# Embedding-bag kernel: the middle of three row pieces of each table rounded by VectorE

### What does this kernel compute?

```python
dense_x = _mlp(dense_features, d_w1, d_b1, d_w2, d_b2)            # 2048 x 512 -> 64
pooled = jax.vmap(lambda tbl, idx:                                 # 26 tables of 12500 x 64 f32
                  jnp.take(tbl, idx, axis=0).sum(axis=1))(emb_tables, sparse_features)  # bags of 50
emb_x = jnp.transpose(pooled, (1, 0, 2)).reshape(B, -1)
features = jnp.concatenate([dense_x, emb_x], axis=1)
logits = _mlp(features, o_w1, o_b1, o_w2, o_b2)                    # 1728 -> 512 -> 1
```

### Which lines change?

The rounding of piece 1 of each table, of the pieces 0, 1 and 2 that are split, moves from ScalarE's program to VectorE's. There it stands directly in front of the subtraction that takes the same piece's rest, as a `tensor_copy` of the same 128x1792 values, with its own semaphore, which the subtraction waits for. Pieces 0 and 2 stay with ScalarE.

```diff
+DVE_ROUNDED = (1,)
...
+        piece_rounded_dve = sem("piece_rounded_dve")
...
                 while pieces < NS * SPLITS and piece_due(split_piece(pieces)) <= i + ACT_LEAD:
-                    round_piece(pieces)
+                    if pieces % SPLITS not in DVE_ROUNDED:
+                        round_piece(pieces)
                     pieces += 1
...
             for n in range(pieces, NS * SPLITS):
-                round_piece(n)
+                if n % SPLITS not in DVE_ROUNDED:
+                    round_piece(n)
...
-            def take_rest(n):
+            def round_piece(n):
 
                 m = split_piece(n)
                 first, rows = rows_of(m)
-                dve.wait_ge(piece_rounded, n + 1)
+                dve.wait_ge(piece_loaded[m % PIECES], 16 * (m // PIECES + 1))
+                if n >= RING:
+                    dve.wait_ge(rows_summed, blocks_through(split_piece(n - RING)))
+                dve.tensor_copy(planes[:, n % RING, 0:rows, 0, :].bitcast(F32R), raw[:, first:first + rows, :]) \
+                    .then_inc(piece_rounded_dve, 1)
+
+            def take_rest(n):
+
+                m = split_piece(n)
+                first, rows = rows_of(m)
+                t, q = divmod(n, SPLITS)
+                if q in DVE_ROUNDED:
+                    round_piece(n)
+                    dve.wait_ge(piece_rounded_dve, len(DVE_ROUNDED) * t + DVE_ROUNDED.index(q) + 1)
+                else:
+                    dve.wait_ge(piece_rounded, (SPLITS - len(DVE_ROUNDED)) * t + len([p for p in range(q) if p not in DVE_ROUNDED]) + 1)
                 dve.tensor_tensor(planes[:, n % RING, 0:rows, 1, :].bitcast(F32R), raw[:, first:first + rows, :],
                                   planes[:, n % RING, 0:rows, 0, :], ALU.subtract) \
                     .then_inc(piece_split, 1)
```

### What did one profiled run look like?

One profiled execution on the slowest core, in us unless ns is written; L12 is line 12 of the kernel. 1 busy time (PEld: TensorE's weight loads), 2 busy tenths in 40 slices (PEclk: granted clock), 3 DMA queues, 4 the chain that ended last, 5 costly groups with the idle time before them and its releaser, 6 DMA issues.

```text
span 693.9 us, 15104 instructions; the slowest of 8 cores (688.2 to 693.9 us)
## 1 busy us (share of the span) xinstructions
PE 607.2 (88%) x5990; PEld 488.8 (70%) x5990; DVE 634.8 (91%) x414; ACT 652.0 (94%) x491; POOL 459.3 (66%) x213
## 2 busy tenths in 40 slices
PE   1878899899899989998998999989989999998986
PEld 1667767668677677686676777776766777766764
DVE  8888999998999999989999999899999999999922
ACT  3989999999999999999999999899999999999960
POOL 7888989888899898988998988988960000000000
PEclk9989999999999999999999999999999999999999
DMA  5283654635555455356555445464463344442500
GB/s 168 76 240 80 209 132 110 179 131 150 153 158 138 119 150 173 95 157 172 136 141 162 145 134 162 89 211 118 113 181 120 115 132 159 136 148 79 176 29 0
DMA packets 45654, 95.03 MB, mean 137 GB/s; under 512 B 26711, under 2 KB 28609, under 8 KB 45586
## 3 DMA queue, kind: packets, MB, share of 16 engines
q1 hardware_dynamic: 19410, 85.69, 36.3%
q0 software_dynamic: 24368, 6.67, 9.8%
q10 hardware_dynamic: 1808, 1.71, 1.0%
HBM read 94.04 MB, written 0.00 MB: 136 GB/s over the span
## 4 chain that ended last, share of the span: by engine, by line
ACT 46%; PE 35%; issue 17%; DVE 1%; DMA 1%; ACTq 0%; DVEq 0%
ACT counts L562 34%; PE acc L414 15%; PE slots L392 11%; ACT planes L532 10%; PE hidden L461 4%; PE acc L418 3%; PE turned L446 1%; ACT feat_t L543 1%; PE hidden L429 1%; DMA idx<-pair_idx 1%; DVE hot_high L606 0%; PE hidden L474 0%; DVE planes L632 0%; DVE high L590 0%; DVE hot_high L667 0%
## 5 line engine op out<-in xcount | busy, mean ns | idle before, releaser
L562 ACT ACTIVATE counts<-slots 128x1568 fp32r<-128x1568 uint8 x384 | 549.1, 1598 | 13.7 <-PE slots L392 13.2
L374 POOL DMA_INDIRECT bag_part<-tables,bag_idx_sb x200 | 450.5, 2252 | 54.6 <-issue 52.1
L414 PE MATMUL acc<-counts,planes 128*128 128x256 f32 x2016 | 314.5, 297 | 2.9 <-ACT feat_t L543 2.2
L392 PE MATMUL slots<-hot_low,hot_high 115*128 115x98 bf16 x3072 | 209.2, 210 | 77.7 <-ACT counts L562 62.1
L392 PEld LDWEIGHTS slots<-hot_low,hot_high 115*128 115x128 bf16 x3072 | 160.2, 98 | 163.5 <-issue 141.9
L414 PEld LDWEIGHTS acc<-counts,planes 128*128 128x128 f32 x2016 | 261.4, 191 | 5.2 <-issue 5.2
L606 DVE TENSOR_TENSOR hot_high<-iota,high 114x4096 bf16<-114x4096 uint16 x96 | 219.6, 2287 | 0.0
L606 DVE TENSOR_TENSOR hot_low<-iota,low 114x3136 bf16<-114x3136 uint16 x96 | 171.8, 1790 | 15.9 <-PE slots L392 14.6
L632 DVE TENSOR_TENSOR planes<-raw,planes 128x1792 fp32r<-128x1792 f32 x72 | 145.9, 2026 | 19.3 <-ACT planes L532 17.2
L532 ACT ACTIVATE planes<-raw 128x1792 fp32r<-128x1792 f32 x72 | 130.9, 1818 | 7.2 <-PE acc L414 7.2
L625 DVE TENSOR_SCALAR hot_low<-hot_low 50x3136 bf16<-50x3136 bf16 x96 | 93.8, 977 | 10.2
(11 more groups left out here) (30 smaller groups left out, 31.9 us busy)
## 6 DMA issues: line engine op xcount, KB each, us to landing
raw<-tables SPq DMA_DIRECT2D x72, 896.0 KB, 5.4
raw<-tables SPq DMA_DIRECT2D x24, 448.0 KB, 3.4
w<-ow_counted SPq DMA_DIRECT2D x24, 256.0 KB, 2.7
bag_part<-tables,bag_idx_sb POOLq DMA_INDIRECT x200
idx<-pair_idx SPq DMA_DIRECT2D x12, 114.0 KB
raw<-dw_t ACTq DMA_DIRECT2D x1, 1024.0 KB, 8.7
w<-dense_t ACTq DMA_DIRECT2D x1, 512.0 KB, 6.3
w<-ow_gathered SPq DMA_DIRECT2D x4, 128.0 KB, 2.8
```

What stands on the lines that cost most here:

```text
L374: pool.indirect_dma_start(bag_part[:, set_of(m), j * D:(j + 1) * D], None, all_rows, bass.IndirectOffsetOnAxis(ap=bag_idx[:, n:n + 1], axi ...
L392: last = pe.matmul(slots[:, step % SLOTS, i * STRIDE:i * STRIDE + LOW], hot_high[0:K1, r % HOTS, pair // 2, :, pair % 2], hot_low[0:K1, r ...
L414: mm = pe.matmul(acc[:, 0:NB], planes[:, split % RING, first + r, :, :].rearrange("p s d -> p (s d)").bitcast(F32R), counted_row(t, a, r). ...
L562: act.activation(stored(t, k).bitcast(F32R).rearrange("p a r (i s) -> p a r i s", s=2), src, ACT.Copy) \
```

### How fast was the old version?

| what | before |
|---|---|
| time, median of 3 | 693.7 us |
| the profiled execution's own time | 695.48 us |
| its span, slowest core | 693.9 us (the others 688.2 to 692.2) |
| ScalarE (ACT) busy | 652.0 us, 94% of the span |
| VectorE (DVE) busy | 634.8 us, 91% |
| TensorE matmuls (PE) busy | 607.2 us, 88% |
| GpSimd (POOL) busy | 459.3 us, 66%, none after about 470 us |
| chain that ended last | ACT 46%, PE 35%, issue 17%, DVE 1% |
| granted TensorE clock | 0.99 of full speed |

### What happened to the run time?

Slower: a run takes 2.0% more time than it did.

The changed kernel takes 707.5 us (median of 4 runs, 707.40 to 707.63) beside 693.7 us: 1.0199 times the time before, 95% interval 1.0179 to 1.0219, so 13.8 us slower. Its profiled execution took 707.5 us with a span of 705.9 us on core 0. Times and ratios here leave out the runs that a lower granted clock of one die slowed clearly: one of the kernel before (714.6 us), one of four of the changed kernel with a shortened turning (713.4 us), and four of ten with the copy left out (711.6 to 716.1 us).

What follows compares the result with a forecast made beforehand. ScalarE was taken to set the pace, VectorE right behind; with the copy VectorE needs 26.66 + 1.1 + 0.1 = 27.85 us a table against 27.3, over about 23 tables 12.5 us more: 706 us, range 698 to 718.

Steps and rivals of the forecast that it cites:

- Who bounds the kernel before: Long middle of the run: ScalarE is busier, with 46% of the chain; VectorE is right behind at 26.66 us a table.
- ScalarE falls well below 26 us a table: ScalarE, each table: losing one rounding of 1.82 us takes it well below 26 us, so it stops setting the pace.
- What VectorE has to spare: VectorE, each table: 26.66 us of own work against a 27.3 us average leaves some 0.6 us.
- Over about 23 tables that is 12.5 us: Whole run: the pace going from 27.3 to 27.85 us a table adds 12.5 us, giving 706 us.
- The price of the copy: VectorE's added copy: 7.2 KB at the one-source scaling's 6.4 KB a partition and us take 1.1 us, an estimate.
- The 0.10 us of its hand-over: VectorE, between copy and subtraction: the subtraction waits for the copy's end, adding 0.1 us a table.
- The rival in which the copy runs at the subtraction's pace: VectorE's copy takes 2.03 us, a table 28.8 us, the kernel about 728 us; no chance of its own given.
- the one in which it takes 0.55 us: VectorE's copy passes elements, not bytes, at the scaling's rate: 0.55 us; part of the way to about 692 us.
- ScalarE's slack cannot buy this back: Each table after the change: ScalarE's freed time recovers none of VectorE's added work, because VectorE then always has work.
- The new pace, 27.85 us: VectorE, each table after the change: 26.66 + 1.1 + 0.1 = 27.85 us, up from 27.3 us.
- The strongest way to the other side: Copy 0.55 us, most of the 0.10 us hidden, VectorE about 27.2 us a table: about 692 us; faster had chance 0.05.

### Why was the prediction right?

The forecast was 706 us in a range of 698 to 718 us; measured were 707.5 us. The main cause of the 13.8 us is that VectorE gets 1.29 us more work in every table (a copy of 1.19 us and a gap of 0.10 us behind it), while before it had only 0.37 us to spare in an ordinary table (26.93 us, of which its own work is 26.56) and ScalarE, which was relieved, had been the engine without a gap. With the copy left out again and ScalarE's relief kept, an ordinary table falls from 27.86 to 26.56 us; with ScalarE's work put back and the copy kept, the table stays at 27.86 us and the kernel takes 708.3 us.

- Who bounds the kernel before: right. ScalarE was busy for 70.00 us of a stretch of 70 us, and VectorE was close behind: it needs 26.56 us a table without any copy, for which the prediction had 26.66 us (it took off the 0.17 us of a wait as recorded; without a wait VectorE's next instruction starts some 0.08 us before the recorded end of the last, so the wait cost about 0.25 us). With ScalarE relieved and no copy on VectorE the table went from 26.93 to 26.56 us, which shows that ScalarE had set the pace.
- "ScalarE falls well below 26 us a table" and stops setting the pace: the second half is right, the first was put too strongly. ScalarE was busy for 25.71 us in an ordinary table of the changed kernel, 1.2 us less than before and not 1.82 us.
- What VectorE has to spare: the 0.6 us were a mean over unlike tables. It had 0.37 us in an ordinary table (26.93 us), and more in the four tables in which TensorE turns gathered rows (28.3 to 28.5 us on core 0). The 27.3 us a table, read on core 7, also held one of 29.34 us, in which the mean granted clock fell to 0.83 of full speed for some 8 us; on core 0 the mean was 27.20 us.
- "Over about 23 tables that is 12.5 us": right in size, in part by luck. On core 0 the 20 tables from the fourth on went from 27.20 to 27.84 us on average, so 0.64 us each and 12.7 us in all: 16 ordinary ones grew by 0.93 us each (+14.9), and the four with a turning shrank by 0.5 to 0.7 us each (-2.2), because their excess vanishes under the new pace. The forecast had a smaller step, 0.55 us, over more tables, 23. The first two whole tables, which it did not treat apart, grew by another 1.8 us together. That is 14.5 us, and the core's span grew from 691.4 to 705.9 us.
- The price of the copy: 1.1 us was worked out from the bytes that a one-source scaling passes (6272 bytes in 0.97 us are 6.5 KB a us, not 6.4, which leaves the 1.1 us as they are). It measured 1.19 us in 16 of the 18 tables beside GpSimd's gathers, and 1.09 us in two of them and in the six behind the last gather. The 0.10 us of its hand-over was met exactly. The rival in which the copy runs at the subtraction's pace (2.03 us) and the kernel takes 728 us is out, and so is the one in which it takes 0.55 us.
- What the Trainium skill says of this price, in "VectorE: DVE Perf Modes", section "Mode 2×_2P — use both read ports for one tensor": a one-source operation between SBUF tensors can use two read ports, and so pass two 32-bit values a cycle, which a two-tensor subtraction can't. This case's trace agrees: the same 1792 values take 1.09 us in the copy and 2.03 us in the subtraction.
- "ScalarE's slack cannot buy this back": right but for 0.8 us, which is what the kernel lost further when ScalarE's rounding was put back.
- The new pace, 27.85 us: measured 27.83 us as the mean of ten tables. The 1.5 us by which the time was missed were not traced to one term. The first two whole tables alone changed by +1.8 us on core 0, +0.7 us on core 4 and -0.7 us on core 7, and the cores of one execution lay 5.7 us apart before and 3.3 us after.
- The strongest way to the other side, 692 us with VectorE at 27.2 us a table, was priced too low. With half of the copy VectorE's table was 27.39 us, and the kernel took 697.6 us; with no copy it was 26.56 us, and it took 691.2 us, since on some cores TensorE then waited up to 5.4 us for GpSimd's gathers before the last turning. A table of 27.2 us lies between the two, so about 694 to 696 us, an estimate. So even a copy for nothing would have gained only some 2.5 us.

What stays open is why a table with a turning in the kernel before was still 0.9 us longer than the others when nine in ten of the turning's matmuls were left out. The trace of that kernel has a wait of 0.46 us of ScalarE in such a table, behind two matmuls of TensorE (1.12 us) that use the turned sums, and 0.15 us for ScalarE's taking them out; no run left these out.

### What carries over to other kernels?

When two engines run the same pipeline within 2% of each other, moving work from the first to the second pays at most their difference, and all beyond it is loss: here 0.37 us of room against 1.29 us of work, 24 times. Take the room from an ordinary stage, count each engine's own work in it without its waits, and price the moved instruction on its new engine with its hand-over. And before hoping for a faster pace, look for the third engine: with the copy left out, GpSimd's gathers, which no one had waited for, came too late for TensorE on some cores. The faster pace of the other two was the smaller part of it: on a core that did not wait the last turning ended at about 561 us in place of 569 us, while the last gather began between 547 and 559 us in place of 514 to 530 us.

### What did the runs show of the hardware that was not expected?

The copy takes 0.10 us longer beside some of GpSimd's gathers. VectorE's timeline of the changed kernel on core 0, only copies, and GpSimd's on the same core, the gathers around them:

```profile
295.06 1.09 DVE L638 CAST planes<-raw 128x1792 fp32r<-128x1792 f32 x1
...
350.70 1.19 DVE L638 CAST planes<-raw 128x1792 fp32r<-128x1792 f32 x1
...
545.73 1.09 DVE L638 CAST planes<-raw 128x1792 fp32r<-128x1792 f32 x1
```

```profile
292.87 2.28 POOL L376 DMA_INDIRECT bag_part<-tables,bag_idx_sb  x1 [0.30 <-issue]
...
347.40 3.60 POOL L376 DMA_INDIRECT bag_part<-tables,bag_idx_sb  x1 [0.30 <-issue]
...
537.09 1.90 POOL L376 DMA_INDIRECT bag_part<-tables,bag_idx_sb  x1 [0.31 <-issue]
```

A gather that is under way when the copy starts runs about 0.30 us into it in the 16 copies of 1.18 to 1.20 us (347.40 + 3.60 = 351.00, start of the copy 350.70), and only 0.09 us into it in the two copies of 1.09 us that GpSimd's gathers also overlap (292.87 + 2.28 = 295.15, start 295.06). With no gather under way the copy takes 1.08 to 1.09 us. The scaling ahead of it takes 0.97 us on average with and without gathers. The Trainium skill, "SBUF — State Buffer", section "A bandwidth-pool intuition that's wrong (but worth ruling out)", says that of GpSimd and a two-port operation of VectorE at the same time one fully blocks. The trace shows VectorE delayed, but not blocked in full: by the profile one gather covers the first 0.30 us of the copy at 350.70 us and the next all from 0.60 us on, and the copy loses 0.10 us of 1.19, the scaling nothing. That a shared port is the cause was not isolated.

GpSimd's gathers take different times with what VectorE does beside them, and not in the order that its load suggests. The mean of the 200 was 2252 to 2300 ns on the eight cores of the kernel before, 2329 to 2393 ns with the whole copy, 2232 to 2304 ns with half of it, but 2418 to 2467 ns with the copy left out. In that last kernel the final gather began at 547.0 to 558.9 us, where it began at 514.4 to 530.2 us before, though VectorE's tables were shorter. Why is not known.
